# Moving value products, a score product and two filler products inside the slot of a software-pipelined transformer block

### Which function is being tuned?

```python
h = patches(x) @ tok_w.T + tok_b                       # 64 x 196 x 128, from 768 values per patch
z = layernorm(h)
q, k, v = z @ q_w.T + q_b, z @ k_w.T + k_b, z @ v_w.T + v_b   # 8 heads of 16
scores = q k^T / 4 + col_bias                          # per head 196 x 196; col_bias from the edge list
h = h + (softmax(scores) @ v) @ o_w.T + o_b
z = layernorm(h)
gate = softmax(relu(z @ gw1 + gb1) @ gw2 + gb2)        # top 2 of 8, softmax of those two weights
h = h + sum_e combine[e] * (gelu(z @ we1[e] + be1[e]) @ we2[e] + be2[e])
```

### What does the change do?

Within a slot the TensorE order becomes: in step 6 first v of `i2` and the first half of the next image's embedding, then the scores, then both groups of value products of `i4` (group 0 stood behind the scores of step 2), then directly the scores of step 0 of the next slot, since the small gate product now follows those. VectorE adds the bias of v in step 6 of the same slot (it did so in step 0 of the next one), and takes the gate's logits behind the row maxima of step 0. As probabilities of four head pairs now stay until step 6, their buffer becomes a ring of five pairs in place of four fixed places.

```diff
-        probs = room1[0:HALF, 0:H * 2 * N].rearrange("p (h c n) -> p h c n", h=H, c=2)
+        probs = room1[0:HALF, 0:PROBS * 4 * N].rearrange("p (r h c n) -> p r h c n", r=PROBS, h=2, c=2)
...
# ScalarE, exponential of a pair
-                            act.wait_ge(s2_done, PAIRS * img.n + u + 1)
-                            wait(act, pv_done, 2 * img.n + h // QUAD - 1)
+                            k = PAIRS * img.n + u
+                            act.wait_ge(s2_done, k + 1)
+                            wait(act, pv_done, 2 * ((k - PROBS) // PAIRS) + (k - PROBS) % PAIRS // 2 + 1)
...
# VectorE: taken from the head of step 0 (i3), put ahead of the row maxima of step 6
+                    if s == 6 and i2.live:
+                        dve.wait_ge(v_done, i2.n + 1)
+                        wait(dve, pv_done, 2 * (i2.n - 3))
+                        v.tensor_tensor(vaug[:, i2.ring, :, :, 0:HD], ...).then_inc(v_ready, 1)
# VectorE: taken from the head of step 0, put behind its row maxima
+                    if s == 0 and i7.live:
+                        dve.wait_ge(gate2_done, i7.n + 1)
+                        v.tensor_tensor(logits[:, i7.ring], ...).then_inc(logits_ready, 1)
...
# TensorE: v and embedding were behind step 6 (embedding as s == 7), the gate product ahead of the scores
+                    if s == 6 and i2.live:
+                        freed(pe, (i1, k_ready, 2 * (i1.n + 1)), (i5, att_ready, 2 * (i5.n + 1)))
+                        for c in range(2):
+                            last_ = mm(ps[0:HALF, PROJ, c * D:(c + 1) * D], ..., wqkv_s[:, 4], start=True, stop=True)
+                        last_.then_inc(v_done, 1)
+                    if s == 6 and ahead.live:
+                        freed(pe, (i6, gate_h_ready, i6.n + 1), (i0, h_ready, i0.n + 1))
+                        embed(ahead, 0)
                     if s % 2 == 0:
                         scores(s)
-                    if s in (2, 6) and i4.live:
-                        attend(i4, s // 4)
+                    if s == 6 and i4.live:
+                        attend(i4, 0)
+                        attend(i4, 1)
+                    if s == 0 and i7.live:
+                        pe.wait_ge(gate_h_ready, i7.n + 1)
+                        freed(pe, (i3, v_ready, i3.n + 1), (i6, att_ready, 2 * (i6.n + 1)), (i8, logits_ready, i8.n + 1))
+                        for c in range(2):
+                            last_ = mm(ps[0:HALF, PROJ, 2 * D + c * NE:2 * D + (c + 1) * NE], ...)
+                        last_.then_inc(gate2_done, 1)
```

More of the change, by code:

```diff
@@ L54 @@
 PAIRS = H // 2
+PROBS = 5
 T_ORDER = (1, 0, 3, 2)
@@ L138, in vit_block @@
         b2_s = sb("b2_s", [P, NPAIR, 2 * D])
-        room1 = sb("room1", [P, max(WR * WW, H * 2 * N)])
+        room1 = sb("room1", [P, max(WR * WW, PROBS * 4 * N)])
         edge_i = room1[:, 0:2 * EJ].bitcast(I32).rearrange("p (a j) -> p a j", a=2)
@@ L526, in slot @@
                         if img.live:
-                            h = 2 * T_ORDER[u]
-                            act.wait_ge(s2_done, PAIRS * img.n + u + 1)
-                            wait(act, pv_done, 2 * img.n + h // QUAD - 1)
-                            nc.scalar.activation(probs[:, h:h + 2].rearrange("p h c n -> p h (c n)"),
+                            k = PAIRS * img.n + u
+                            act.wait_ge(s2_done, k + 1)
+                            wait(act, pv_done, 2 * ((k - PROBS) // PAIRS) + (k - PROBS) % PAIRS // 2 + 1)
+                            nc.scalar.activation(probs[:, k % PROBS].rearrange("p h c n -> p h (c n)"),
                                                  ps[0:HALF, S2:S2 + 2, 0:2 * N], ACT.Exp,
@@ L665, in slot @@
                 for s in range(H):
[L666 to L677, removed]
                     if s == 1 and i7.live:
@@ L770, in slot @@
                         norm_aggr(i5, (stats2_ready, mv2_ready), stats2, mv2)
+                    if s == 6 and i2.live:
+                        dve.wait_ge(v_done, i2.n + 1)
+                        wait(dve, pv_done, 2 * (i2.n - 3))
+                        v.tensor_tensor(vaug[:, i2.ring, :, :, 0:HD], ps[0:HALF, PROJ, 0:2 * D].rearrange(
+                            "p (c h d) -> p c h d", c=2, h=H), vb_s[:].rearrange("p c (h d) -> p c h d", h=H),
+                            ALU.add).then_inc(v_ready, 1)
                     if s % 2 == 0:
@@ L778, in slot @@
                                             AX_X, ALU.max).then_inc(max_ready, 1)
+                    if s == 0 and i7.live:
+                        dve.wait_ge(gate2_done, i7.n + 1)
+                        v.tensor_tensor(logits[:, i7.ring], ps[0:HALF, PROJ, 2 * D:2 * D + 2 * NE].rearrange(
+                            "p (c e) -> p c e", c=2), gb2_s[:], ALU.add).then_inc(logits_ready, 1)
                     if s == 7 and i7.live:
@@ L910, in attend @@
                         last_ = mm(ps[2 * HD * j:2 * HD * (j + 1), PV, g * N:(g + 1) * N], vaug[:, img.ring, c, h],
-                                   probs[:, h, c], start=(c == 0), stop=(c == 1))
+                                   probs[:, (PAIRS * img.n + T_ORDER[h // 2]) % PROBS, h % 2, c], start=(c == 0),
+                                   stop=(c == 1))
                 last_.then_inc(pv_done, 1)
@@ L955, in slot @@
                 for s in range(H):
[L957 to L964, removed]
                     if s == 1 and i8.live:
@@ L980, in slot @@
                         edge_turn()
+                    if s == 6 and i2.live:
+                        freed(pe, (i1, k_ready, 2 * (i1.n + 1)), (i5, att_ready, 2 * (i5.n + 1)))
+                        for c in range(2):
+                            last_ = mm(ps[0:HALF, PROJ, c * D:(c + 1) * D],
+                                       xncols[:, i2.ring2, c * HALF:(c + 1) * HALF], wqkv_s[:, 4], start=True, stop=True)
+                        last_.then_inc(v_done, 1)
+                    if s == 6 and ahead.live:
+                        freed(pe, (i6, gate_h_ready, i6.n + 1), (i0, h_ready, i0.n + 1))
+                        embed(ahead, 0)
                     if s % 2 == 0:
                         scores(s)
-                    if s in (2, 6) and i4.live:
-                        attend(i4, s // 4)
+                    if s == 6 and i4.live:
[5 more added lines that the diff above has]
+                        for c in range(2):
+                            last_ = mm(ps[0:HALF, PROJ, 2 * D + c * NE:2 * D + (c + 1) * NE],
+                                       gate_h[:, c * HALF:(c + 1) * HALF], gw2_s[:], start=True, stop=True)
+                        last_.then_inc(gate2_done, 1)
                     if s == 1 and i1.live:
@@ L1018, in slot @@
                         mm(ps[:, ROWS, 0:N], gw1_s[:], xs_cols[:], start=True, stop=True).then_inc(gate1_done, 1)
[L1019 to L1028, removed]
                     if s == 2 and i6.live:
```

### What did one profiled run look like?

How to read it: one execution, slowest core, us unless ns; L and a number is a source line. 1 busy time by engine, 2 the same in 40 slices (tenths; PEclk the granted TensorE clock), 3 DMA queues, 4 the chain that set the end, 5 groups by cost and what they waited for, 6 DMA issues and landing times.

```text
span 1127.9 us, 36265 instructions
## 1 busy us (share of the span) xinstructions
PE 1061.8 (94%) x11605; PEld 887.0 (79%) x11605; DVE 846.4 (75%) x3560; ACT 696.7 (62%) x1846; POOL 492.6 (44%) x909
## 2 busy tenths in 40 slices
PE   4399999999999999999999999999992999999997
PEld 3277788787787787887887877877751999999997
DVE  6646888888888888888888888888865566666665
ACT  1126666666666666666666666666651666666665
POOL 2112344444454454454454454454433444454444
PEclk9569999999999999999999999999975999999999
DMA  8111222332332232231221221221003788878884
GB/s 252 43 44 45 62 91 87 95 122 87 93 125 87 91 126 87 89 113 60 61 86 60 60 87 60 60 87 39 17 23 89 211 234 233 231 216 238 238 230 129
DMA packets 69785, 126.55 MB, mean 112 GB/s; under 512 B 12122, under 2 KB 36357, under 8 KB 69600
## 3 DMA queue, kind: packets, MB, share of 16 engines
q1 hardware_dynamic: 40992, 71.30, 20.7%
q10 hardware_dynamic: 18400, 33.21, 10.9%
q0 software_dynamic: 10208, 19.71, 5.3%
HBM read 100.63 MB, written 25.10 MB: 111 GB/s over the span
## 4 chain that ended last, share of the span: by engine, by line
PE 71%; DVE 16%; issue 6%; DVEq 4%; DMA 1%; POOL 1%; ACT 1%; SPq 0%; POOLq 0%; ACTq 0%
PE ps L936 18%; PE ps L896 12%; PE ps L910 9%; PE ps L998 4%; PE ps L1062 4%; DVE patches L847 4%; DVE patches L850 4%; DVE patches L859 3%; PE ps L1022 3%; DVE patches L856 3%; PE ps L1004 3%; PE ps L976 2%; PE ps L1018 2%; DVEq L843 2%; PE ps L1057 2%
## 5 line engine op out<-in xcount | busy, mean ns | idle before, releaser
L775 DVE TENSOR_REDUCE rowmax<-ps 98x4 f32<-98x784 f32 x256 | 248.6, 971 | 104.9 <-PE ps L936 104.6
L530 ACT ACTIVATE room<-ps 98x784 f32<-98x784 f32 x256 | 211.0, 824 | 122.2 <-PE ps L943 115.4
L936 PE MATMUL ps<-kside,qside 18*98 18x196 f32 x2048 | 237.3, 350 | 1.8 <-DVE kside L655 1.4
L943 PE MATMUL ps<-qside,kside 18*98 18x196 f32 x2048 | 234.2, 346 | 0.3 <-ACT room L530 0.3
L415 POOL DMA_INDIRECT xsort<-room,pos_i x128 | 128.7, 1005 | 198.0 <-DVE room L697 170.5
L557 ACT ACTIVATE room<-ps,room 128x128 f32<-128x128 f32 x500 | 142.9, 369 | 83.4 <-PE ps L1085 83.4
L936 PEld LDWEIGHTS ps<-kside,qside 18*98 18x98 f32 x2048 | 151.5, 162 | 40.5 <-issue 27.6
L439 POOL DMA_INDIRECT h_out<-patches,room x125 | 122.1, 977 | 138.0 <-DVE patches L859 132.8
L896 PE MATMUL ps<-patches,wtok_s 128*128 128x196 f32 x768 | 158.0, 344 | 9.0 <-DMA ident<-consts_in 8.5
L943 PEld LDWEIGHTS ps<-qside,kside 18*98 18x98 f32 x2048 | 149.7, 160 | 1.5 <-ACT room L530 1.0
L1096 PE MATMUL ps<-w_s,room 128*128 x1000 | 138.2, 281 | 1.1 <-ACT room L557 0.6
(11 more groups left out here) (150 smaller groups left out, 1944.1 us busy)
## 6 DMA issues: line engine op xcount, KB each, us to landing
patches<-x_in SPq DMA_DIRECT2D x64, 588.0 KB, 3.8
room<-wexp_in ACTq DMA_DIRECT2D x125, 258.0 KB
room<-xsort SPq DMA_DIRECT2D x125, 130.0 KB
w_s<-w_in SPq DMA_DIRECT2D x28, 256.0 KB, 4.0
b_s<-b_in SPq DMA_DIRECT2D x28, 128.0 KB, 4.3
xsort<-room,pos_i POOLq DMA_INDIRECT x128, 3.2
h_out<-patches,room POOLq DMA_INDIRECT x125
xsort<-filler SPq DMA_DIRECT2D x1, 1950.0 KB, 10.5
```

What stands on the lines that cost most here:

```text
L530: nc.scalar.activation(probs[:, h:h + 2].rearrange("p h c n -> p h (c n)"), ps[0:HALF, S2:S2 + 2, 0:2 * N], ACT.Exp, scale=float(HD) ** -0 ...
L775: v.tensor_reduce(rowmax[:, img.ring2].rearrange("p c h f -> p h c f")[:, 2 * p:2 * p + 2, :, ROW_MAX], ps[0:HALF, S1:S1 + 2, 0:2 * N].rea ...
L936: last_ = mm(ps[0:HALF, S1 + j, c * N:(c + 1) * N], qside[part, rows_.ring, g, half], kside[part, rows_.ring, g, :], start=True, stop=True)
L943: last_ = mm(ps[0:HALF, S2 + j, c * N:(c + 1) * N], kside[part, turned_.ring, g, half], qside[part, turned_.ring, g, :], start=True, stop= ...
```

### How fast was the old version?

| what | value |
|---|---|
| median of the runs | 1124.42 us |
| profiled execution, its own time | 1129.74 us |
| span of that execution | 1127.9 us |
| TensorE busy (PE) | 1061.8 us, 94% |
| VectorE busy (DVE) | 846.4 us, 75% |
| ScalarE busy (ACT) | 696.7 us, 62% |
| chain that ended last, by engine | PE 71%, DVE 16%, issue 6% |
| score products L936, L943 | 2048 each, means 350 and 346 ns |
| exponential of two heads, L530 | 256, mean 824 ns |
| value products L910 | 2048, mean 339 ns |
| one slot in the middle (from 487.82 to 499.93 us in the chain, the first scores of step 0) | 12.11 us |
| first hidden product of the experts (L1085) | starts at 873.16 us |

### Faster or slower?

Change in run time: +6.3%.

The changed kernel takes 1198.59 us (median of four runs, 1192.88 to 1199.85) against 1123.88 us: ratio 1.0628, 95% interval 1.0589 to 1.0666. It is 75 us slower by the medians, beyond the forecast of 1150 us and its range. The ratio is taken over fast runs, in which the kernel before took from 1122.6 to 1133.34 us, and gives about 71 us.

The account below looks back on a forecast made before the run. TensorE was taken to set the pace in its 12.11 us slot; 0.32 us saved against 0.75 us of waits gave net 0.4 us more per slot, 26 us over some 60 slots, so 1150 us, range 1112 to 1165 us.

Parts of the forecast that it names:

- changes between strip, column-group and whole-array products: TensorE, mid-pipeline: a change of product shape costs about 0.16 us; a slot has ten, after the change eight.
- three waits for ScalarE: TensorE, each slot: three ScalarE results come later against its order, together 0.75 us, net 0.4 us more per slot.
- the normalised rows: Their transpose: rows end about 1.35 us behind second value group, TensorE has about 1.0 us of work; about 0.3 us idling.
- the embedding half: It needs the bank that gate_h (0.42 us) reads, with only v between: about 0.2 us of waiting.
- the attention rows: Behind step 2's scores: turned rows' copy ends about 1.25 us later, transpose comes at 1.0 us; about 0.25 us waiting.
- two changes of 0.16 us: TensorE, each slot: value groups together and scores following at once save two shape changes, 0.32 us less per slot.
- some 60 full slots: Middle of the pipeline: net 0.4 us more per slot over these slots gives 26 us, so 1150 us.
- a saving against one wait: Value groups together: part of the 0.32 us saving, against about 0.25 us at the transpose of the attention rows.

### Why was the prediction wrong?

**The direction was right, and so was the kind of mechanism in the middle.** The prediction said that TensorE saves changes between strip, column-group and whole-array products, and loses more by three waits for ScalarE whose causes now stand too close ahead. The full slot grew from 12.11 to 12.87 us, 42.6 us over 56 slots. That is the largest part of the measured 75 us, and by itself it puts the time at 1166.5 us, already above the range (1112 to 1165 us). The main cause is this: with v, embedding and gate product no longer between the scores of step 6 and those of step 0, the transpose of the normalised rows comes while ScalarE is still at the sums of the second value group and at the rows themselves. When ScalarE copied the sums behind the normalised rows instead, and nothing else changed, the slot fell to 12.44 us (0.43 of the 0.76 us) and the time to 1166.04 us. When the embedding half was put back behind the value groups, it was 12.35 us and 1161.98 us.

**Sizes of the waits.** They were put at 0.30, 0.25 and 0.20 us. Measured were 0.43 us for the normalised rows (the slot without that wait), 0.23 us for the attention rows (0.40 against 0.17 us in the chain) and 0.29 us for the embedding half, whose bank ScalarE still reads for the gate's hidden layer `gate_h` (1.29 against 1.00 us). The largest miss is the first, and its working holds less well than its result. The rows were said to end 1.35 us behind the value groups and TensorE to have work for about 1.0 us. Measured from the end of the groups at 510.81 us, the rows ended after 1.28 us, and the weight load of TensorE's last product ahead of their transpose after 1.16 us. That leaves 0.12 us of the kind of wait that was counted. The larger part was not in the estimate: another 0.23 us passed from the end of the rows to the load for their transpose, and the transposes then moved the chain on by 0.36 us, where they took 0.22 us without a wait.

**Size of the saving.** It was put at two changes of 0.16 us, 0.32 us. The pieces give 0.12 us at v and 0.15 us at the value groups (1.46 for 1.61 us where nothing else moved), and the scores of step 0, gate product and transpose took 1.51 us even without the wait, 0.07 us more than the 1.44 us before. That nets 0.20 us. The Trainium skill, in "TensorEngine Tiling (Array Packing)", Key Properties, says that a change of the tiling mode drains the engine. The trace agrees that a change costs time, 0.32 against 0.17 us for two like transposes; that it is a drain no row shows. With both sizes right, the sum is -0.20 + 0.43 + 0.23 + 0.29 = +0.75 us for the forecast +0.43 us. That step was mis-sized by almost half: 26 us were forecast for the middle and 42.6 us measured.

**Fill and drain were taken to be unchanged; this step failed.** The gain or loss was counted over "some 60 full slots" and nothing else. With the new order in slots 5 to 63 only, the kernel took 1166.1 us, so the first five and last eight slots cost 32 us of the 75; the traces of the kernel before and the changed kernel put 26 us there. Of the 49 us by which the forecast fell short, that is the larger part. In the fill there are no value products yet; the new order then has nothing at all between the scores of step 6 and the next ones, which wait 1.08 us for VectorE's row maxima, and v waits 0.73 us for VectorE's k. In the trace TensorE then stayed at 1.2 GHz until 98.5 us, but for 3.5 us from 64.3 us on, while before it worked without a pause from 51.6 us and was at 2.4 GHz from 78.5 us. With useless products in these pauses the clock was up at 61.0 us and the kernel took 1183.57 us, 15 us less. So filling the pauses of about a microsecond gave back a fifth of the loss, by the earlier rise of the clock; nothing in the sum had stood for either. It is not shown that the change had taken exactly this: the fill as a whole lost 13.2 us, and with filled pauses the clock rose 17.5 us sooner than in the kernel before. An estimate from the two rises: 16.5 us more at half the clock (98.5 - 78.5 - 3.5) cost at most about 8 us, so about 5 us or more of the 13.2 are something else. The Trainium skill, in "TensorE: Matmul & The Clock Gate", What's actually happening, describes a gate with the two levels 1.2 and 2.4 GHz, set by how busy the engine has recently been. The traces agree on the two levels. With the second part the run with filled pauses agrees, but the old order of the first slots reached 2.4 GHz at 78.5 us in one execution and at 64.0 us in another, so the order alone doesn't settle it.

**The drain.** The clock falls in the drain too, before and after the change, but no run took the drain's 13 us apart. TensorE's granted clock is the third number from the end. The kernel before:

```profile
830.00:840.00 10.00, 9.13 (x71) 5.81 (x63) 3.05 (x25) 5.06 (x11) 3.58 (x7) 0.64 0.07 21
840.00:850.00 10.00, 7.77 (x42) 5.08 (x41) 6.75 (x53) 3.26 (x10) 4.19 (x10) 0.50 0.07 20
```

The changed kernel:

```profile
860.00:870.00 10.00, 9.06 (x125) 6.81 (x118) 8.79 (x36) 6.08 (x14) 4.32 (x8) 0.99 0.07 22
870.00:880.00 10.00, 9.78 (x72) 7.27 (x71) 5.42 (x22) 3.22 (x8) 2.23 (x3) 0.50 0.07 22
```

The kernel with the new order in slots 5 to 63 only:

```profile
870.00:880.00 10.00, 7.19 (x76) 4.69 (x74) 6.07 (x47) 6.12 (x14) 3.75 (x9) 0.99 0.07 22
880.00:890.00 10.00, 5.38 (x22) 3.49 (x20) 5.16 (x44) 3.04 (x9) 5.64 (x10) 0.50 0.10 31
```

The transpose of the expert plan, with which the second part begins, starts at 864.67, 933.59 and 900.09 us. The clock falls about 32 us ahead of it before the change, about 64 us ahead with the new order (it was up again for 3.4 us from 910.9 us on), and about 20 us ahead with the old order in the drain and the new one in the middle. How much of the 13 us of the drain is the clock and how much the waits stays open.

**What the grouping of the value products itself did.** It was priced as a saving against one wait, a small loss. Alone, with the fillers (v, the embedding half, the gate product) in their old places, it gave 1137.35 us, 0.8% slower. Moving the fillers alone gave 1198.23 us, with a slot of 12.78 us, there in part by a wait for VectorE's row maxima. So it is the move of the fillers that makes the loss, and the probabilities' ring and the grouping were nearly harmless.

### What carries over to other kernels?

Products that look like loose filler between two dependent steps may be what hides another engine's work. Before moving them, take for each wait the time from the cause's end through the other engine's whole queue to the user, and add the hand-over (here 0.06 to 0.26 us), and compare it with what is left between the two. Do the same sum for the fill and the drain, where some stages are missing: the same order can have nothing between cause and use there, and short pauses can cost more than their length: here filling five pauses, 4.3 us together, brought 15 us. If a result waits behind one that is later needed on the same engine, swap the two there before moving anything on the busy engine.

### What did the hardware show that was not expected?

- Adding TensorE work made the kernel 15 us faster (1183.57 for 1198.59 us). TensorE was busy for 8.3 to 9.3 of every 10 us from 60 us on in the fill, and at 1.2 GHz for most of it; in the changed kernel the clock reached the higher level near 64 us and fell again near 68 us, after the pause of 1.08 us that ended at 65.96 us.
- The time at which the clock rises is not fixed for one order: with the old order in the first slots it rose at 78.5 us in the kernel before and at 64.0 us in the kernel with the new order in the middle only. What else sets it no run shows.
- From ScalarE's last instruction on the normalised rows (ends at 512.09 us) to TensorE's transpose (512.35 us) passed 0.26 us. From the one on `gate_h` (ends at 507.13 us) to the embedding (507.19 us) it was 0.06 us. No run took this difference apart.
